# Attention over 64-wide heads in split fp32: the maximum pass in two 64-row tiles of the array

**Trace summary.** How to read it: one execution, slowest core, us unless ns; L and a number is a source line. 1 busy time by engine, 2 the same in 40 slices (tenths; PEclk the granted TensorE clock), 3 DMA queues, 4 the chain that set the end, 5 groups by cost and what they waited for, 6 DMA issues and landing times. The chain is left out here.

```text
span 3945.4 us, 65569 instructions
## 1 busy us (share of the span) xinstructions
PE 3655.5 (93%) x16432; PEld 2880.2 (73%) x16432; DVE 3249.6 (82%) x5454; ACT 2618.0 (66%) x3861; POOL 2705.9 (69%) x1148
## 2 busy tenths in 40 slices
PE   4999999998899999999879999999887999999988
PEld 2787877876578787876657878787665787778866
DVE  6888878897788888889778888888978887888885
ACT  2677767776367777777537777777753776777774
POOL 4677777774467777777357777777735777777772
PEclk8999999998899999999889999999988999999999
DMA  2212112121322212112232122211222222122122
GB/s 96 49 41 44 40 31 44 41 64 69 118 43 41 44 41 43 41 38 64 78 103 43 41 43 41 44 41 38 62 94 86 42 41 44 41 43 41 38 62 75
DMA packets 281638, 210.58 MB, mean 53 GB/s; under 512 B 191120, under 2 KB 207504, under 8 KB 279184
## 3 DMA queue, kind: packets, MB, share of 16 engines
q1 hardware_dynamic: 281232, 205.92, 21.1%
HBM read 65.05 MB, written 48.23 MB: 29 GB/s over the span
## 5 line engine op out<-in xcount | busy, mean ns | idle before, releaser
L438 POOL TENSOR_TENSOR pl<-probs,ph 128x1024 fp32r<-128x1024 f32 x1024 | 2449.8, 2403 | 869.6 <-ACT ph L564 864.0
L705 DVE TENSOR_REDUCE nm<-ps 128x1 f32<-128x512 f32 x2048 | 1389.8, 685 | 347.6 <-PE ps L1020 340.6
L560 ACT ACTIVATE probs<-ps 128x512 f32<-128x512 f32 x2048 | 1109.4, 593 | 464.6 <-PE ps L1069 425.0
L564 ACT ACTIVATE ph<-probs 128x1024 fp32r<-128x1024 f32 x1024 | 1085.9, 1060 | 302.6 <-PE ps L1050 289.1
L1049 PE MATMUL ps<-ph,v_hl 128*128 128x512 f32 x2048 | 828.3, 404 | 58.4 <-POOL pl L438 31.7
L1068 PE MATMUL ps<-q_hh,k_hl 128*128 128x512 f32 x2048 | 819.0, 400 | 31.3 <-issue 26.7
L1069 PE MATMUL ps<-q_lm,k_h 128*128 128x512 f32 x2048 | 811.8, 396 | 0.0
L1050 PE MATMUL ps<-pl,v_hl 128*128 128x512 f32 x2048 | 811.4, 396 | 0.0
L1020 PE MATMUL ps<-k_hl,q_hh 128*128 128x512 f32 x2048 | 702.6, 416 | 60.8 <-DVE nm L705 34.0
L723 DVE TENSOR_TENSOR ps<-ps,probs 128x512 f32<-128x512 f32 x896 | 620.6, 693 | 70.3 <-ACT probs L560 65.4
L727 DVE TENSOR_TENSOR ps<-ps,probs 128x512 f32<-128x512 f32 x896 | 620.0, 692 | 6.6
(11 more groups left out here) (105 smaller groups left out, 2832.6 us busy)
## 6 DMA issues: line engine op xcount, KB each, us to landing
q_hh<-rs SPq DMA_DIRECT2D x224, 128.0 KB, 2.3
k_hl<-rs SPq DMA_DIRECT2D x224, 128.0 KB, 2.4
xb<-in_x_dram SPq DMA_DIRECT2D x16, 1024.0 KB, 8.2
z_scratch<-xb SPq DMA_DIRECT2D x16, 1024.0 KB, 4.6
vt<-z_scratch SPq DMA_DIRECT2D x64, 256.0 KB, 3.0
out_dram<-vt SPq DMA_DIRECT2D x64, 256.0 KB, 3.1
k_h<-rs SPq DMA_DIRECT2D x112, 128.0 KB, 2.4
q_lm<-rs SPq DMA_DIRECT2D x112, 128.0 KB, 2.4
```

Of the source, the lines that this page charges most:

```text
L438: nc.gpsimd.tensor_tensor(pl[:, u % 2, :], probs[:, u % 2, :], ph[:, u % 2, :], ALU.subtract).then_inc(pl_ready, 1)
L560: e = nc.scalar.activation(probs[:, u % 2, i * W:(i + 1) * W], ps[:, BANK_S[(2 * u + i + 64 * s) % 3], :], ACT.Exp, scale=SCALE).then_inc( ...
L564: nc.scalar.activation(ph[:, u % 2, :], probs[:, u % 2, :], ACT.Copy).then_inc(ph_ready, 1)
L705: nc.vector.tensor_reduce(nm4[:, q % 2, i, kc:kc + 1], ps[:, BANK_MX[n % 2], :], op=ALU.max, axis=AX.X, negate=True).then_inc(mx_free[n % ...
```

**Old kernel.**

| | before |
|---|---|
| median of 3 runs | 3950.65 us (3946.09 to 3952.14) |
| profiled execution, time | 3947.13 us |
| profiled execution, span | 3945.4 us |
| PE (TensorE matmul) busy | 3655.5 us, 93% |
| PEld (weight load) busy | 2880.2 us, 73% |
| DVE (VectorE) busy | 3249.6 us, 82% |
| ACT (ScalarE) busy | 2618.0 us, 66% |
| POOL (GpSimd) busy | 2705.9 us, 69% |
| granted TensorE clock, mean | 0.964 |

**Reference program.**

```python
xn = _layernorm(xp, gamma1, beta1)            # (b, 2048, 512)
q, k, v = split(xn @ w_qkv + b_qkv)           # 8 heads, dh = 64
scores = einsum('bhqd,bhkd->bhqk', q, k) * scale
attn = softmax(scores, axis=-1)
o = einsum('bhqk,bhkd->bhqd', attn, v)
o = _layernorm(o, gamma2, beta2) @ w_out + b_out + xn
return x + o
```

**Patch.** The tile with the high half of k above its remainder is `k_hl`; the high half of q lies in both halves of `q_hh`. Before, a maximum matmul contracted all 128 rows, so high q times high k plus high q times low k. Now it contracts 64 rows, high times high: the even ones in rows 0 to 63, the odd ones in rows 64 to 127. For the odd ones the high half of k must lie in rows 64 to 127 of some tile; that is `k_h1`, whose row of ones moves to the lower partitions, and with it the remainder of q and the row of maxima in `q_lm` change places. The number of matmuls, their columns, the reductions and the transfers stay as they are.

```diff
@@ @@
-                sp.dma_start(k_h1[s][0:DH, w].bitcast(F32), k_hl[s][0:DH, w].bitcast(F32)).then_inc(dup_in, 16)
+                sp.dma_start(k_h1[s][DH:P, w].bitcast(F32), k_hl[s][0:DH, w].bitcast(F32)).then_inc(dup_in, 16)
@@ @@
-                sp.dma_start(k_h1[s][0:DH, w].bitcast(F32), rs[DH:P, 0, :]).then_inc(spread_in, 16)
+                sp.dma_start(k_h1[s][DH:P, w].bitcast(F32), rs[DH:P, 0, :]).then_inc(spread_in, 16)
                 sp.wait_ge(qk_lo, h * NT + t + 1)
-                sp.dma_start(q_lm[s][0:DH, w].bitcast(F32), rs[0:DH, 1, :]).then_inc(spread_in, 16)
+                sp.dma_start(q_lm[s][DH:P, w].bitcast(F32), rs[0:DH, 1, :]).then_inc(spread_in, 16)
@@ @@
-                        sp.dma_start(q_lm[s][DH:DH + 1, k:k + P].bitcast(F32), nm[:, q % 2, i:i + 1].bitcast(F32)).then_inc(row_in[q], 16)
+                        sp.dma_start(q_lm[s][0:1, k:k + P].bitcast(F32), nm[:, q % 2, i:i + 1].bitcast(F32)).then_inc(row_in[q], 16)
@@ @@
-                    zeros, one = (c[DH:P, 0:1].to_broadcast([P - DH, T]) for c in (zero, ones))
-                    nc.gpsimd.tensor_tensor(k_h1[s][DH:P, :], one, zeros, ALU.add).then_inc(rows_set, 1)
-                    nc.gpsimd.tensor_tensor(q_lm[s][DH:P, :], zeros, zeros, ALU.add).then_inc(rows_set, 1)
+                    zeros, one = (c[0:DH, 0:1].to_broadcast([DH, T]) for c in (zero, ones))
+                    nc.gpsimd.tensor_tensor(k_h1[s][0:DH, :], one, zeros, ALU.add).then_inc(rows_set, 1)
+                    nc.gpsimd.tensor_tensor(q_lm[s][0:DH, :], zeros, zeros, ALU.add).then_inc(rows_set, 1)
@@ @@
-                nc.vector.scalar_tensor_tensor(out=q_lm[s][0:DH, w], in0=ps[0:DH, bank, :], scalar=b_qk[0:DH, :],
+                nc.vector.scalar_tensor_tensor(out=q_lm[s][DH:P, w], in0=ps[0:DH, bank, :], scalar=b_qk[0:DH, :],
                                                in1=q_hh[s][0:DH, w], op0=ALU.add, op1=ALU.subtract)
@@ @@
-                nc.tensor.matmul(ps[:, BANK_MX[n % 2], :], q_hh[s][:, qs:qs + P], k_hl[s][:, kc * W:(kc + 1) * W],
+                rows = slice(0, DH) if n % 2 == 0 else slice(DH, P)
+                keys = k_hl[s] if n % 2 == 0 else k_h1[s]
+                nc.tensor.matmul(ps[:, BANK_MX[n % 2], :], q_hh[s][rows, qs:qs + P], keys[rows, kc * W:(kc + 1) * W],
                                  start=True, stop=True).then_inc(mx_full, 1)
```

**Outcome.** The kernel now needs 3.4% more time.

| | before | after |
|---|---|---|
| median | 3951.03 us | 4082.4 us (4077.86 to 4090.38) |
| ratio | | 1.0337, 95% interval 1.0318 to 1.0356 |
| profiled execution, time | 3947.13 us | 4080.09 us |
| its span | 3945.4 us | 4078.3 us |
| granted TensorE clock, mean | 0.964 | 0.962 |

The kernel became slower by 131 us (4082.4 - 3951.03). The granted clock is lower by 0.002 only; 0.2% of the span is some 8 us, so the clock is not the reason.

What follows compares the result with a forecast made beforehand. The prediction took TensorE to bound the attention stage, VectorE close behind. Shorter pairs in units with projections gave 118 us; VectorE's debt, exposed loads and passages, about 40%, left 70 us, so 3880 us, between 3815 and 4040.

Steps and rivals of the forecast that it cites:

- adverse case: Pair of maximum matmuls: array empties between forms, pair 0.74 us against 0.45, time near 4060 us; chance of slower 0.34.
- TensorE bounds the attention stage, with VectorE close behind: Attention stage: TensorE busy 50.72 of 51 us, VectorE 42.60, in a stretch dense with projections.
- only units with projections gain: Attention units: VectorE needs 2.76 us a unit, so only 16 of 32 units a head shorten, 118 us.
- the two tiles stream at once: Pair of maximum matmuls: both stream together, at best 0.45 us becomes about 0.23, over 1,024 pairs 230 us.
- loads and passages take only about 40% of the gain: Around each pair: weight loads of 0.19 us and passages between 128 and 64 rows stay partly exposed, leaving 70 us.
- reductions, exponentials and transfers don't matter: Attention stage: the change leaves every VectorE reduction, every exponential and every transfer as it is.

**Why the prediction was wrong.**

I forecast 3880 us, faster, within 3815 to 4040 us; the kernel took 4082 us, slower by 3.4%, outside the range. My own adverse case, in which the array has to empty at each change of form, near 4060 us, lay above the top of that range, though I had given slower a chance of 0.34: the range was too narrow for the chances.

**The main cause.** TensorE changes from 128-row to 64-row matmuls and back in nearly every unit (a unit is one block of 512 queries against 256 keys, with one pair of maximum matmuls), and each change, a passage, costs 0.20 us: what comes next starts 0.09 us later behind the last matmul, and 0.11 us of its weight load isn't hidden behind a matmul. Two passages cost 0.41 us by the trace after (the spacings 0.32, 0.43 and 0.34 us make 1.09 us, where three even spacings of 0.23 us, one of them for both tiles, would make 0.68 to 0.69); streaming both tiles at once gives back 0.23 us. The net is 0.18 us a pair (the stretch from the matmul ahead of a pair to the second one behind it, 0.91 us, became 1.09 us), 184 us if it held for 1,024 pairs, and 131 us shows in the time. When, with both maximum matmuls in the same 64 rows, the passages were doubled in 848 units by moving one of the two between 128-row matmuls, the time rose by 300 us (4272.81 to 4572.44 us, one run each); when the matmuls went back to 128 rows and everything else of the change stayed, it returned to 3950.93 us.

The Trainium skill states the rule: TensorEngine Tiling (Array Packing), Key Properties, has it that a change of the tiling mode, though not of the tile, drains TensorE. The traces here agree: 0.20 us at each change of form, and none between two matmuls of one 64-row tile. The overlap itself is in the Trainium skill too, in TensorE: Matmul & The Clock Gate, Why this matters for your kernels, with at most 4 ns between the starts of tiles side by side; the trace agrees as far as its rows of 0.01 us can tell, with pairs at 641.79 and 641.80 us, or both at 645.66 us.

**That TensorE bounds the attention stage, with VectorE close behind, so that only units with projections gain: right in the main.** A pair shortened to 0.23 us without any change of form (256 columns at 128 rows, half of the keys left out of the maxima) saved 115 us; had TensorE bound every unit, it would have been up to 236 us, and had VectorE bound them, nothing. I had put the most that could reach the end at 118 us. That 115 and 118 us lie so close is in part luck: I had counted 16 x 32 = 512 units with projections, where the traces have 432 (the last heads of an image have fewer), so by my own rule it would have been 99 us; those 432 gave 84 us, and units without projections gave 30 us that I had put at nothing.

**That the two tiles stream at once: right.** With both matmuls in one tile the kernel took 4272.81 us, 190 us more than with two tiles, and the stretch around the pair grew by 0.23 us.

**That loads and passages take only about 40% of the gain: the step that failed.** This term had no row under it. Forty per cent of 0.23 us is 0.09 us a pair; the two passages cost 0.41 us, more than the whole overlap. The trace of before held its parts: a matmul's length of 0.39 us at a spacing of 0.23 us leaves 0.16 us of tail, and a first matmul behind a wait was 0.50 us long, with 0.11 us of its load (638.14 to the next load at 638.25) inside:

```profile
638.14 0.50 PE L1020 MATMUL ps<-k_hl,q_hh 128*128 128x512 f32 x1 [0.28 <-DVE nm L705]
...
638.14 0.19 PEld L1020 LDWEIGHTS ps<-k_hl,q_hh 128*128 128x128 f32 x1 [0.71 <-DVE nm L705]
638.25 0.19 PEld L1068 LDWEIGHTS ps<-q_hh,k_hl 128*128 128x128 f32 x1
```

Together with the forecast I had worked out a pair of 0.74 us for the case that the array has to empty, and a time near 4060 us. Measured, the pair with its passages came to 0.64 us (0.23 + 0.41): each passage held 0.09 us of delay and 0.11 us of a load, where I had put 0.16 us of emptying at each and a load of 0.19 us at one. And it hit more units than the 500 I counted: 131 us at 0.18 us each are some 730 units' worth, and summed over the units of the traces, those with projections lost 71 us and those without 52 us. The two errors nearly cancelled, so that 4060 us lay close to 4082 us partly by luck; but of the cases that I had named, the adverse one was right. I had made it the less likely one without a row that spoke against it.

**That reductions, exponentials and transfers don't matter: right.** With the row of ones, the row of maxima and their transfers in the new places, but maximum matmuls of 128 rows, the kernel took what it took before (ratio 1.0003, interval 0.9993 to 1.0012).

**What to carry to other kernels.**

Two 64-row tiles side by side halve the streaming time of their matmuls, but the gain is per matmul and the cost per change of form: here 0.23 us saved a pair against 0.41 us for going there and back. By these numbers an uninterrupted group of 64-row pairs of 512 columns would begin to pay from the second pair on (0.46 against 0.41 us). That is an estimate for a stream that nothing holds up, and no run shows such a group. This kernel has groups of 14 maximum matmuls in the opening of each image, but with two PSUM banks for the maxima they wait for reductions of 0.685 us each, and one such group took 10.67 us after the change and 10.38 us before. Half the columns at 128 rows, in contrast, gave 115 us; that kernel leaves out half of the keys, so it is no replacement, but it says to look first for a saving that leaves the form alone.

When a stream of matmuls is dense, read spacings (start to start), not busy shares: TensorE's busy share rose from 93% to 94% while the kernel got slower, and the signs of the loss were matmuls of 0.50 us among those of 0.39 and weight loads idle on "issue".

**What the runs showed that I had not expected.**

- A passage costs the same in both directions, 0.20 us (a spacing of 0.43 us in place of 0.23), and repeated at every matmul it nearly doubles the time of each.
- Two matmuls in the same 64 rows, one behind the other, hide the second load as two of 128 rows do (0.73 us for both, with one exposed load of 0.11 us). Loads are exposed by the change of form, not by sharing rows.
- The share of a change in TensorE's time that reaches the end depends on its sign and size: 115 of at most 236 us for 0.23 us less a pair, 131 of 184 us for 0.18 us more, and 190 of 236 us for another 0.23 us on top (the last from one run). A saving comes mostly from the 432 units with projections (84 us, against 30 us from the others), a cost from both kinds (71 and 52 us). It fits that more of a term counts the further TensorE lies above VectorE's pace, but no run was made to test that by itself.
